# Attention inside a routed macaron layer: two heads per stationary block of values, a third buffer of probabilities, and other loading of the normed rows

**Trace summary.** The page is one execution under the profiler, slowest core; times in us unless marked ns, Lnnn a source line. Parts: engine busy times, 40 slices in busy tenths (PEclk is TensorE's granted clock), DMA queues, the critical chain, the costliest instruction groups (busy, mean ns, idle before and its releaser), DMA issues.

```text
span 1053.9 us, 25776 instructions
## 1 busy us (share of the span) xinstructions
PE 870.3 (83%) x8196; PEld 698.1 (66%) x8196; DVE 773.6 (73%) x3681; ACT 661.9 (63%) x1434; POOL 587.8 (56%) x723
## 2 busy tenths in 40 slices
PE   7735999999557898888988888888887269999995
PEld 6724999999524665555655555666554159999995
DVE  5494877777548888887888888888873957665663
ACT  5535777677214677776776767767665267777762
POOL 4104777777326555665555566655433047777773
PEclk9999999999857999999999999999999569999998
DMA  9075111111275333344443334444310431111110
GB/s 291 2 164 110 48 46 52 51 46 49 77 201 146 104 105 95 96 122 108 108 114 97 100 90 122 108 122 107 97 30 1 116 75 48 48 47 50 49 46 21
DMA packets 80044, 92.39 MB, mean 88 GB/s; under 512 B 9668, under 2 KB 70796, under 8 KB 74920
## 3 DMA queue, kind: packets, MB, share of 16 engines
q1 hardware_dynamic: 70952, 73.62, 26.3%
q0 software_dynamic: 8960, 17.14, 5.6%
HBM read 59.15 MB, written 30.48 MB: 85 GB/s over the span
## 4 chain that ended last, share of the span: by engine, by line
PE 36%; DVE 23%; DMA 12%; ACT 10%; issue 10%; POOL 6%; SPq 2%; ACTq 0%; POOLq 0%; DVEq 0%
DVE bank L1228 10%; PE bank L1467 6%; ACT prob L901 4%; DMA prob<-token_rows,ids 4%; DMA q_stack<-negmaxT 4%; PE bank L1435 3%; POOL prob L599 3%; PE bank L1436 3%; PE bank L1437 3%; PE bank L1504 3%; PE bank L1566 3%; DVE maxs L1228 3%; PE bank L1382 2%; PE bank L1550 2%; DMA x<-norm_space,ids 2%
## 5 line engine op out<-in xcount | busy, mean ns | idle before, releaser
L1228 DVE CUSTOM_DVE_ANT_0 bank<-bank,mask_qk 128x256 f32<-128x256 f32 (+1 forms) x1024 | 331.0, 390 | 78.5 <-PE bank L1529 74.4
L650 POOL TENSOR_SCALAR_AFFINE_SELECT prob<-prob 128x512 f32<-128x512 f32 x256 | 158.7, 635 | 186.1 <-ACT prob L901 185.8
L901 ACT ACTIVATE prob<-bank 128x512 f32<-128x512 f32 x384 | 219.5, 606 | 40.0 <-PE bank L1545 25.8
L599 POOL DMA_INDIRECT prob<-token_rows,ids x140 | 144.3, 1031 | 113.0 <-DVE ids L1137 70.7
L1182 DVE TENSOR_TENSOR ffn_space<-ffn_space,bank 128x512 f32<-128x512 f32 x140 | 96.1, 686 | 81.4 <-ACT ffn_space L776 57.6
L1467 PE MATMUL bank<-down_s,ffn_space 128*128 x1120 | 150.9, 278 | 5.2 <-DVE ffn_space L1182 4.9
L1228 DVE DVE_READ_ACCUMULATOR2_ANT maxs<- 128x1 f32 x1024 | 144.5, 141 | 0.0
L1467 PEld LDWEIGHTS bank<-down_s,ffn_space 128*128 128x128 f32 x1120 | 136.9, 192 | 10.4 <-issue 9.6
L754 ACT ACTIVATE pv_s<-prob 128x128 f32<-128x128 f32 x140 | 67.3, 492 | 69.8 <-DMA prob<-token_rows,ids 69.5
L1545 PE MATMUL bank<-q_stack,k_stack 98*128 98x256 bf16 x512 | 99.7, 277 | 10.5 <-DMA q_stack<-negmaxT 9.8
L1529 PE MATMUL bank<-k_stack,q_stack 96*128 96x256 bf16 x512 | 96.9, 282 | 8.3 <-DMA k_stack<-qk_parts 4.8
(11 more groups left out here) (192 smaller groups left out, 1976.7 us busy)
## 6 DMA issues: line engine op xcount, KB each, us to landing
q_stack<-qk_parts SPq DMA_DIRECT2D x32, 576.0 KB
k_stack<-qk_parts SPq DMA_DIRECT2D x96, 192.0 KB
qk_parts<-ffn_space SPq DMA_DIRECT2D x64, 192.0 KB, 2.3
token_rows<-rows SPq DMA_DIRECT2D x16, 528.0 KB, 7.9
rows<-in_x SPq DMA_DIRECT2D x8, 512.0 KB, 7.1
prob<-token_rows,ids POOLq DMA_INDIRECT x140, 2.5
rows<-x SPq DMA_DIRECT2D x4, 520.0 KB, 7.5
rows<-x SPq DMA_DIRECT2D x2, 780.0 KB, 9.0
```

Source lines behind the costliest of these rows:

```text
L599: g.indirect_dma_start(slot_rows[:, u, :], None, row_dram[r][:, :], bass.IndirectOffsetOnAxis(ap=ids[:, s:s + 1], axis=0), bounds_check=TO ...
L650: g.affine_select(out=some, in_=some, compare_op=ALU.is_ge, fill=0.0, base=0, pattern=[[0, 4], [1, P]], channel_multiplier=-1).then_inc(pr ...
L901: s_.activation(dst, src[:, :], ACT.Exp).then_inc(st_free, 1)
L1228: ins = v_.tensor_tensor_reduce(src[:, j * keys:(j + 1) * keys], src[:, j * keys:(j + 1) * keys], mask_qk[:, 0:keys], 1.0, LEAST, ALU.add, ...
```

**Starting point.**

| | before |
|---|---|
| median of the timed runs | 1060.32 us |
| profiled execution, its own time | 1055.66 us |
| span of its profile | 1053.9 us |
| TensorE matmul busy | 870.3 us (83%) |
| VectorE busy | 773.6 us (73%) |
| ScalarE busy | 661.9 us (63%) |
| GpSimd busy | 587.8 us (56%) |
| granted TensorE clock, mean of the span | 0.948 of full speed |
| routing and sorting | about 0 to 82 us |
| first feed-forward half | about 82 to 283 us |
| attention and second sort | about 283 to 860 us |
| second feed-forward half | about 860 to 1054 us |

**Task.**

```python
x = x + 0.5 * _L0_ffn_ref(_layernorm(x), macro_w, micro_w, gate_w, up_w, down_w)
x = x + _L0_attn_ref(_layernorm(x), Wq, bq, Wk, bk, Wv, bv, Wo, bo, attn_scale)
x = x + 0.5 * _L0_ffn_ref(_layernorm(x), macro_w, micro_w, gate_w, up_w, down_w)

# attention
scores = jnp.einsum('bqhd,bkhd->bhqk', q, k) * attn_scale[0]
attn = softmax(jnp.where(mask, -inf, scores))       # causal after a swap of blocks of 64
out = jnp.einsum('bhqk,bkhd->bqhd', attn, v).reshape(B, T, C) @ Wo.T + bo
# feed-forward: each token goes to one of 4 groups; both experts of the group, 256 wide, are computed
out = jnp.einsum('te,tef,efd->td', w, silu(gate) * up, down_w)
```

**Change tried.** The stationary block of a band now holds the values of two heads (16 columns) and two columns of ones, and is multiplied by the probabilities of both heads at once. A batch has two products, of eight heads each, in place of four. The first half is multiplied in the third quarter of its own batch, the second half at the head of the next iteration. The bank PV is copied out, transposed and divided once for each half. The buffers of probabilities become three, which the groups use in turn. Values of alternate pairs of batches have buffers of their own.

The normed rows x1 are loaded in four pieces, the last of 48 tiles behind the first parts of q and k. The constant rows of the stacks are filled by one DMA beside each slot pair from the third on, and not at the end of the sort. The transposes of xn2 and the second router's product stand later in the iteration, and the scales of the norm are computed in two parts.

```diff
-X1_CHUNKS = (0, 2, 8, 16, 24, 32, 40, 52, NT)
+X1_CHUNKS = (0, 2, 8, 16, NT)
+SCALED = 16
+DENOM = 2 * HD
+PROBS = 3
-        v_aug = sb("v_aug", [P, 4, HEADS, VCOL])
+        v_aug = sb("v_aug", [P, 2, 4, HEADS // 2, VCOL])
+        prob1_third = sb("prob1_third", [P, 4, SEQ])
+        pv_half = [pv_s[:, :, :], norm_space[:, 512:1024].rearrange("p (w t) -> p w t", w=2)]
...
             def fill_stacks():
-                sp.wait_ge(inv_used, STEPS)
                 sp.wait_ge(fill_ready, 1)
+                fills = [0]
+
+                def after_pair():
+                    fills[0] += 1
+                    sp.wait_ge(f_gate, 2 * (2 + fills[0]))
...
+                            after_pair()
                             sp.dma_start(stack[64:KMAX, u, :, :].rearrange("p h t -> p (h t)").bitcast(F32).rearrange(
                                 "p (a t) -> p a t", t=SEQ), zeros).then_inc(stacks_ready, 16)
...
-                for c in range(8):
+                def load_x1(c):
                     chunk = slice(X1_CHUNKS[c], X1_CHUNKS[c + 1])
                     sp.dma_start(rows[:, chunk, 0:XROW], x1_tiles[:, chunk, :]).then_inc(x1_in[c], 16)
+
+                for c in range(3):
+                    load_x1(c)
...
                 write_parts(1, 1)
+                load_x1(3)
                 send_negmax(0, 0, 0)
...
-                wait(act, pv_done, 8 * n)
-                src = BA[:, :].rearrange("p (t h d) -> p t h d", t=4, d=HD)
-                for g in range(HEADS // BANDS):
-                    heads, k = slice(BANDS * g, BANDS * (g + 1)), g % 3
-                    ins = s_.copy(v_aug[:, :, heads, 9 * k:9 * k + HD], src[:, :, heads, :])
-                ins.then_inc(a_free, 1)
+                wait(act, pv_done, 4 * n - 4)
+                src = BA[:, :].rearrange("p (t m c) -> p t m c", t=4, c=2 * HD)
+                s_.copy(v_aug[:, n % 2, :, :, 0:2 * HD], src).then_inc(a_free, 1)
...
-                        wait(act, pv_done, 4 * b + g - 1)
+                        wait(act, pv_done, 2 * b + (-1, 0, 0, 1)[g])
...
+                def evac_values(b, half):
+
+                    act.wait_ge(pv_done, 2 * b + half + 1)
+                    if b >= 1:
+                        act.wait_ge(b_full, use_b(b, half) + 1)
+                    s_.copy(pv_half[half], PV[:, :].rearrange("p (a q) -> p a q", a=2)).then_inc(pv_out, 1)
...
                     if has["prev"]:
-                        act.wait_ge(pv_done, 4 * b)
-                        s_.copy(pv_s[:, :, :], PV[:, :].rearrange("p (a q) -> p a q", a=2)).then_inc(pv_out, 1)
+                        evac_values(b - 1, 1)
...
                     if has["main"]:
-                        exps(b, 2, (1, 2))
...
+                        evac_values(b, 0)
                         exps(b, 3, (0,))
...
-                for c in range(2, 8):
-                    dve.wait_ge(x1_in[c], 16)
-                rsqrt(rows[:, 8:NT, RSTD], ln1_rstd[:, 8:NT], NT - 8)
...
+                dve.wait_ge(x1_in[2], 16)
+                scale_rows(8, SCALED)
                 norm_pair(2)
...
                     if has["prev"]:
-                        divide(b)
+                        divide(b, 0)
                     if ahead:
-                        maxima(b + 1, range(6, 12))
+                        maxima(b + 1, range(6, 9))
+                    if has["prev"]:
+                        divide(b, 1)
+                    if ahead:
+                        maxima(b + 1, range(9, 12))
                         split_negmax(b + 1)
+                    if b == 1:
+                        dve.wait_ge(x1_in[3], 16)
+                        scale_rows(SCALED, NT)
...
-            def weigh_values(b, g, u):
...
+            def weigh_values(b, half):
+
+                pe.wait_ge(pr_masked, 8 * b + 4 * half + 4)
+                wait(pe, pv_out, 2 * b + half)
+                dst = PV[:, :].rearrange("p (j q) -> p j q", j=2)
+                tile0 = 2 * (b % 2)
+                for keys in (1, 0):
                     for band in range(BANDS):
...
+                        m = BANDS * half + band
+                        values = v_aug[:, b // 2 % 2, tile0 + keys, m, :]
+                        pair = slice(m % 2 * 2, m % 2 * 2 + 2)
+                        rows_of = slice(VCOL * band, VCOL * (band + 1))
+                        weights = probs(b, m // 2)[1 - keys][:, pair, :]
+                        ins = t_.matmul(dst[rows_of, :, 0:SEQ if keys else P], values, weights, start=(keys == 1),
+                                        stop=(keys == 0), skip_group_check=True)
                 ins.then_inc(pv_done, 1)
...
                     if has["prev"]:
-                        weigh_values(b - 1, 3, 1 - u)
+                        weigh_values(b - 1, 1)
...
-                            if g == 2 and k == 0 and has["prev"]:
-                                att_transposes(b)
                             if g == 3 and k == 0 and has["prev2"]:
-                                router2(b)
+                                xn2_transposes(b)
...
                             if has["prev"]:
-                                pv_transposes(b)
+                                pv_transposes(b, 0)
                         if g == 1:
-                            if has["main"]:
-                                weigh_values(b, 0, u)
                             if has["a"]:
                                 project(wq_s, use_q(n + 2), r)
+                            if has["prev"]:
+                                pv_transposes(b, 1)
                         if g == 2:
-                            if has["prev2"]:
-                                xn2_transposes(b)
-                            if has["main"]:
-                                weigh_values(b, 1, u)
                             if has["a"]:
                                 project(wk_s, use_k(n + 2), r)
-                        if g == 3:
                             if has["prev"]:
-                                project_out(b)
+                                att_transposes(b)
                             if has["main"]:
-                                weigh_values(b, 2, u)
+                                weigh_values(b, 0)
+                        if g == 3 and has["prev"]:
+                            project_out(b)
```

More of the change, by code:

```diff
@@ L58 @@
 TWO_BF16_ONES = 1.0 + 127 / 2 ** 16
-X2_STEPS = 4
+X2_STEPS = 5
 def macaron(nc, x, wq, bq, wk, bk, wv, bv, wo, bo, attn_scale, macro_w, micro_w, gate_w, up_w, down_w, out,
@@ L121, in macaron @@
         pos = sb("pos", [P, NT], I32)
-        pos_i = sb("pos_i", [P, P, INV], I32)
         slot_f = sb("slot_f", [P, SLOTS])
@@ L139, in macaron @@
         slot_out = norm_space[:, 0:RING * XROW].rearrange("p (u c) -> p u c", c=XROW)
-        snT_hi = sb("snT_hi", [P, 2, PAIR], F32R)
-        snT_lo = sb("snT_lo", [P, 2, PAIR], F32R)
+        snT = also("snT", [P, 2, 2, PAIR], F32R)
+        snT_hi, snT_lo = snT[:, 0, :, :], snT[:, 1, :, :]
+        thirds = sb("thirds", [P, 2 * 4 * P])
+        prob0_third = thirds[:, 0:4 * P].rearrange("p (h t) -> p h t", t=P)
         up_ring1 = also("up_ring1", [P, 6, 512], F32R)
@@ L169, in macaron @@
         xn2 = sb("xn2", [P, 2, C])
-        xn2T = sb("xn2T", [P, SEQ])
+        xn2T = thirds[:, 4 * P:6 * P]
         sn = pv_s[:, :, :].rearrange("p w (k c) -> p w k c", c=C)
@@ L228, in macaron @@
         f_scat = [sem(f"slot_scattered{u}") for u in range(RING)]
-        x1_in = [sem(f"x1_in{i}") for i in range(8)]
+        x1_in = [sem(f"x1_in{i}") for i in range(4)]
         ln1_done = sem("ln1_done")
@@ L289, in macaron @@
         slot_hot = hot_space[:, hot_at[1]:hot_at[2]].rearrange("p (w c u) -> p w c u", w=HOTS, u=INV)
+        pos_i = hot_space[:, 7168:8192].bitcast(I32).rearrange("p (c u) -> p c u", u=INV)
         onehot = pv_s[:, 0, :].rearrange("p (g t) -> p g t", g=GROUPS)
@@ L339, in use_b, with probs @@
         def use_b(b, j):
[L340 to L346, removed]
+            if b == 1:
+                return {0: 0, 1: 1, 2: 2, 5: 3}[j]
+            if b == BATCH + 1:
+                return 6 * b - 11 + j
+            return 6 * b - 8 + j
+        B_USES = use_b(BATCH + 1, 4) + 1
+        def probs(b, g):
+            slot = (4 * b + g) % PROBS
+            if slot == 2:
+                return prob1_third, prob0_third
+            return prob1[:, 4 * slot:4 * slot + 4, :], prob0[:, 4 * slot:4 * slot + 4, :]
         def stages(i, v):
@@ L564, in ones_of_values @@
             def ones_of_values():
[L565 to L568, removed]
+                step(g.memset(v_aug[:, :, :, :, :], 0.0))
+                columns = v_aug[:, :, :, :, :].rearrange("p r k h c -> p (r k h) c")
+                for j in range(2):
+                    step(g.memset(columns[:, :, DENOM + j * HD:DENOM + j * HD + 1], 1.0))
                 pool.sem_inc(ones_ready, 1)
@@ L603, in ffn @@
                 pool.wait_ge(weights_lo, 1)
```

(97 more changed lines are left out.)

**Effect.** Slower: a run takes 1.8% more time than it did.

The changed kernel takes 1080.34 us (median of five runs, 1078.63 to 1086.9) against 1060.53 us before (1059.05 to 1062.9): a ratio of 1.0179 with a 95% interval of 1.0152 to 1.0207, some 20 us slower. So the two spans differ by 31 us, and distances inside a stage are safer to compare than spans.

What follows compares the result with a forecast made beforehand. It held that no single engine fills a batch of about 15.5 us and that order decides. Gains of 3 us (steady stretch), 3 (start of attention) and 2 (first gather) sum to 8: 1052 us, range 1036 to 1070.

Steps and rivals of the forecast that it cites:

- the steady stretch: Attention's run of batches of about 15.5 us: a net gain of 0.1 us a batch, 3 us in all.
- the start of attention: First parts' write and the read behind it: 5 us less with most of x1 held back, 2 us returning; 3 net.
- the first gather: The gather taking 4.54 us beside the fills, against a median of 2.5 on the page: 2 us less.
- The product's own length: Products of values: 16 wider matmuls about 3.2 us a batch against some 3.4; block at the head 0.86 to about 1.6.
- The failing step: Steady stretch: busy time hardly moves, order decides; head growth against relief and earlier maxima nets 0.1 us gained a batch.
- The relief in the middle: Two products leave each batch's middle and a third probabilities buffer frees the exponentials, so VectorE's maxima come sooner; no separate size.
- In front of the scores: Block at each batch's head: grows from 0.86 to about 1.6 us, less some 0.4 in an even batch.
- The starts: Called surer: 3 us net around the first parts' write and read, and 2 us at the first gather.
- The way to slower: Head block 0.75 us longer on the chain in all 31 batches, +23 less 5 at the starts: near 1078 us; slower 0.20.

**Why the prediction was wrong.**

It forecast 1052 us, from a gain of 3 us in the steady stretch, 3 us at the start of attention and 2 us at the first gather. Measured were 1080.34 us against 1060.53. The main cause is that the product of values that stands between the last mask of one batch and the scores of the next grew from 0.86 to 1.50 us, and that nearly every microsecond of it is a microsecond of the batch: 0.88 us added there made each batch 0.86 us longer, 0.43 us taken away made it 0.43 us shorter.

- **The product's own length** was forecast well: about 1.6 us at the head, 1.50 measured, and about 3.2 us a batch for 3.0. Two heads per block halve the instructions and double the columns of each, and the four bands work at once. The Trainium skill, in TensorEngine Tiling (Array Packing), Key Properties, says that tiles of the array run their matmuls in parallel, independently of each other; the trace agrees, since sixteen records of 0.4 to 0.6 us each take 1.50 us together.
- **The failing step** is the balance in the steady stretch: "I count a net gain of 0.1 us a batch". The growth at the head was taken as paid for by the products that leave the middle and by VectorE's maxima coming sooner. They did not: VectorE's wait for the products under the maxima grew from 2.3 to 2.8 us a batch. From send to send of the maxima, an undisturbed pair of batches went from 30.13 to 31.25 us, a loss of 0.56 us a batch. With the head's wide matmuls issued twice (0.88 us more) the kernel took 1100.0 us and every batch was 0.86 us longer; without its narrow ones (0.43 us less) a pair was 0.86 us shorter. At this price, one for one, the growth of 0.64 us is worth 1.28 us a pair, and 1.12 were lost: all other parts of the change together gave back about 0.16 us. The price was not tried below a product of 1.06 us. The loss is uneven. In the odd batch the transfer of the maxima had released the scores 2.50 us after the send, with the product hidden beside it; now the product releases them, 3.11 us after it, and the maxima are sent 0.34 us later at the batch's end. In the even batch the rest of the batch gave the growth back (15.06 us from the start of the product to the next send before, 15.04 after). Over 15 pairs 1.12 us make about 17 us, an estimate from these distances.
- **The relief in the middle** was worth less. A microsecond added there costs 0.74 us and one removed brings 0.47 (1.30 for 1.76 us, 0.40 for 0.86 us a pair). What left it was less than two products: three of 0.79 us became one of 1.47 us, as long as two of the old ones, on which the last group's exponentials and a copy of the bank wait. What these and the four more transposes cost was not tried apart.
- **"In front of the scores"** is not itself the fault. With the product moved behind the first scores the kernel took 1121.7 us, and even its smallest pair of batches was only 0.28 us shorter: in the stretch looked at, the transfer of the maxima had nothing to cover it, TensorE stood still for 4.15 us, and its clock fell. So the product at the head also fills time in which the scores could not start anyway.
- **The starts** came out as stages and not as time. The first gather became 2.0 us shorter, as forecast. The first parts' write and the read behind it were to become 5 us shorter together; the write did by 2.6 us, the read grew by 0.8, and the first maxima were sent 4.4 us earlier. But the last piece of x1, 3120 KB ahead of the first maxima, held their transfer until about 332 us, and the next send came 5.8 us later than before; the prediction had 2 us for this. At the third send the profiled execution was 5.0 us behind. With that piece loaded with the others again the kernel took 1077.3 us, 3 us less, with overlapping intervals. Of the 2 us of the first gather 0.5 were left at the end of the feed-forward half; why was not tried.
- **Not forecast: the end of attention.** From the last send of maxima to the write of the sorted rows the profiled execution took 40.96 us where it was 34.95. Of the 6.0 us, 2.6 are two products at the lower clock; the rest was not tried.
- **Not forecast: the clock.** In four of 13 pairs of the profiled execution (one before) TensorE's granted clock fell to 0.50 at the head's product, after a wait for the mask, and such a batch lasted 1.6 us longer. The Trainium skill, in TensorE: Matmul & The Clock Gate, Part 1, describes two clocks, 1.2 and 2.4 GHz, chosen by how busy the engine has been; the trace agrees on the two levels, with 1.00 during the wait and 0.50 in the product. It does not show what decides, since heads without a fall have nearly the same wait in front of them. How many such falls the timed runs have is open.

The way to slower that the prediction named, a longer head on the chain in every batch for 23 us, less 5 at the starts, 1078 us, is what happened in its main part. That its figure lies so near 1080 is in part luck: the steady stretch lost about 17 us and not 23, and the starts gave nothing.

**What to carry to other kernels.**

Merging four products of a batch into two halved the instructions and saved only 0.4 us of 3.4 (3.0 us); what counts is which side of a wait the merged piece stands on. Price a stretch by doubling or cutting a known piece in it and reading the distance between two fixed events in undisturbed iterations: here the same microsecond was worth 1.0 at the head of a batch and between 0.47 and 0.74 in its middle. Before work is moved out of a gap, see what it covers: the gap may belong to a transfer that then lies bare.

**What the runs showed of the hardware.**

- Small transfers suffered behind a large one issued by the same engine: the two transfers of 8 KB of maxima, issued together in 1.2 us and landing in about 2 us elsewhere, took 8.07 us to issue behind a piece of 3120 KB, and the second 5.56 us to land. With that piece issued earlier, the first two were issued in 1.22 us.
- A kernel with more work can run at a better clock: with 0.88 us more of matmuls at the head of every batch the mean granted clock of the profiled execution was 0.950 against 0.938, no pair showed the fall, and about a quarter of the added time did not appear in the total (20 of 27 us). The timed runs lie closer, at 0.944 to 0.950 against 0.938 to 0.946.
